# Low-part one-hots of an edge sort written in the counting pass and read again in the placing pass

**Trace summary.** How to read it: one execution, slowest core, us unless ns; L and a number is a source line. 1 busy time by engine, 2 the same in 40 slices (tenths; PEclk the granted TensorE clock), 3 DMA queues, 4 the chain that set the end, 5 groups by cost and what they waited for, 6 DMA issues and landing times.

```text
span 2145.7 us, 35382 instructions
## 1 busy us (share of the span) xinstructions
PE 1449.9 (68%) x8172; PEld 1079.0 (50%) x8172; DVE 1484.4 (69%) x4938; ACT 1103.7 (51%) x2948; POOL 1150.1 (54%) x1076
## 2 busy tenths in 40 slices
PE   7566648888888888864444432443333359999998
PEld 3455425555555655543333322443333347777776
DVE  8999957777777777754554445555555538888887
ACT  0788826666666666642333321111111139999998
POOL 2566653555555554325666647777777743333332
PEclk9767869999999999985555556667666679999999
DMA  4587733333333333211111112333333345555653
GB/s 118 216 304 292 300 98 93 102 105 99 97 100 105 106 99 97 80 36 38 41 39 41 41 36 58 59 59 59 60 59 59 55 125 196 204 196 200 203 194 132
DMA packets 134719, 246.68 MB, mean 115 GB/s; under 512 B 33639, under 2 KB 47721, under 8 KB 131734
## 3 DMA queue, kind: packets, MB, share of 16 engines
q1 hardware_dynamic: 94678, 195.17, 26.4%
q0 software_dynamic: 40000, 51.04, 12.1%
HBM read 118.15 MB, written 123.17 MB: 112 GB/s over the span
## 4 chain that ended last, share of the span: by engine, by line
PE 43%; DVE 20%; issue 17%; POOL 8%; ACT 8%; DMA 2%; DVEq 1%; ACTq 0%; POOLq 0%; SPq 0%
PE pb L1539 8%; PE pb L1532 8%; POOL xs_room L795 4%; PE pb L1400 4%; PE pb L1488 4%; POOL agg_tab L809 4%; PE pb L1513 3%; PE pb L1426 3%; PE pb L1412 3%; PE pb L1411 3%; DVE a_stat L916 2%; PE pb L1489 2%; PE pb L1525 2%; ACT ar L1595 2%; DVE ar L909 2%
## 5 line engine op out<-in xcount | busy, mean ns | idle before, releaser
L697 POOL DMA_INDIRECT xin<-in_x_dram,slots_a x200 | 225.6, 1128 | 267.8 <-issue 240.6
L1513 PE MATMUL pb<-msg,same 128*128 128x128 f32 x800 | 152.6, 378 | 282.6 <-DVE msg L1249 251.0
L1513 PEld LDWEIGHTS pb<-msg,same 128*128 128x128 f32 x800 | 148.1, 290 | 286.8 <-issue 286.8
L795 POOL DMA_INDIRECT xs_room<-x_tab,slots_d x200 | 195.7, 978 | 63.0 <-issue 61.2
L1539 PE MATMUL pb<-w2m,hid_room 128*128 128x128 f32 x1568 | 191.2, 275 | 0.8 <-DVE ar L1285 0.8
L1532 PE MATMUL pb<-agg,w1m 128*128 128x512 f32 x392 | 188.2, 603 | 1.3 <-ACT agg L1800 1.3
L1539 PEld LDWEIGHTS pb<-w2m,hid_room 128*128 128x128 f32 x1568 | 182.9, 192 | 1.5 <-DVE ar L1285 1.0
L809 POOL DMA_INDIRECT agg_tab<-xs_room,e_rows x100 | 157.6, 1576 | 38.4 <-issue 29.9
L1788 ACT COPY xs_room<-pb 128x512 f32<-128x512 f32 x25 | 14.6, 585 | 310.1 <-PE pb L1513 296.6
L1426 PE MATMUL pb<-w2g,xx_t 128*128 128x130 f32 x800 | 118.0, 292 | 72.2 <-issue 61.8
L1595 ACT ACTIVATE ar<-ar,a_bias,a_rstd 128x128 f32<-128x128 f32 x392 | 160.8, 482 | 0.2 <-DVE a_bias L928 0.2
(11 more groups left out here) (230 smaller groups left out, 3889.8 us busy)
## 6 DMA issues: line engine op xcount, KB each, us to landing
g_tab<-same SPq DMA_DIRECT2D x23, 1105.0 KB, 4.3
agg_tab<-same SPq DMA_DIRECT2D x29, 872.0 KB, 6.1
ax<-in_x_dram SPq DMA_DIRECT2D x98, 256.0 KB, 3.4
x_tab<-ar SPq DMA_DIRECT2D x98, 256.0 KB, 2.1
ar<-agg_tab SPq DMA_DIRECT2D x98, 256.0 KB, 2.9
out_dram<-xin SPq DMA_DIRECT2D x98, 256.0 KB, 2.4
ax<-x_tab SPq DMA_DIRECT2D x50, 256.0 KB, 2.7
ae<-x_tab SPq DMA_DIRECT2D x48, 256.0 KB, 2.7
```

Of the source, the lines that this page charges most:

```text
L697: gp.indirect_dma_start(out=rows[:, k, j], out_offset=None, in_=x, in_offset=bass.IndirectOffsetOnAxis(ap=slots_a[:, k, j, c:c + 1], axis= ...
L795: gp.indirect_dma_start(out=rows[:, k, j], out_offset=None, in_=x1_tab, in_offset=bass.IndirectOffsetOnAxis(ap=slots_d[:, k, j, c:c + 1], ...
L1513: last = te.matmul(pb[k][0:P, j * D:(j + 1) * D], same4[:, k, i, j * P:(j + 1) * P], msg2[:, i, 0:D], start=(i == 0), stop=(i == U - 1))
```

**Timings so far.**

| | before |
|---|---|
| time, median of 3 runs | 2145.08 us (2142.27 to 2147.43) |
| the profiled execution | 2147.46 us, span 2145.7 us |
| busy in the span | PE 1449.9 us, DVE 1484.4 us, ACT 1103.7 us, POOL 1150.1 us |
| 12 to 55 us (counting), 43 us | DVE 39.78 us busy, PE 39.18 us, ACT 1.07 us, PE clock 0.99 |
| 62 to 275 us (placing), 213 us | DVE 203.19 us busy, ACT 179.84 us, PE 132.11 us, POOL 130.48 us, PE clock 0.76, DMA share 0.77 |

**Computes.**

```python
def gat_layer(x, W, a, src, dst, n_nodes, concat):        # 8 heads, then one output layer
    h = x @ W
    score = (h @ a[:f])[src] + (h @ a[f:])[dst]
    edge_e = jnp.exp(-jax.nn.leaky_relu(score, ALPHA))
    rowsum = jax.ops.segment_sum(edge_e, src, num_segments=n_nodes)
    msg = jax.ops.segment_sum(edge_e[:, None] * h[dst], src, num_segments=n_nodes)
    h_prime = msg / (rowsum[:, None] + EPS)
    return jax.nn.elu(h_prime) if concat else h_prime
...
x = _layernorm(x + _L0_gnn_ref(x, edge_index, ...))               # rows without an edge: elu(x)
x = _layernorm(x + _L1_gnn_ref(x, edge_attr_128, ..., edge_index)) # masked messages, then a 2-layer MLP
return x
```

**Patch.** The counting pass writes the low one-hots of all 100 tiles into `xs_room` (seen as bf16, 100 x 256 values for each partition: its whole room), each tile at an address computed from the turn. The placing pass no longer builds them: its counting matmuls and its table reads take them from there, again at a computed address. The table read is written with `scalar_tensor_tensor` in place of `tensor_tensor_reduce`. The semaphore `hot_ready` goes. The scratch that stood in `xs_room` moves into three buffers that are first used later (`xin`, `hid_room`, `x1s`).

```diff
@@ -58,19 +58,23 @@
 
 
         xs_all = sb("xs_room", [P, T * D])
-        room = {"early": 0, "late": 0}
+        lows = xs_all[:].bitcast(BF16).rearrange("p (t l) -> p t l", l=LO)
+        xin = sb("xin", [P, 4, U, D])
+        hid_room = sb("hid_room", [128, 2, 2, G])
+        x1s = sb("x1s", [P, 2, U, D])
+        rooms = {"late": [xs_all[:], 0, T * D],
+                 "tables": [xin[:].rearrange("p w u d -> p (w u d)"), 0, 4 * U * D],
+                 "runs": [hid_room[:].rearrange("p w c e -> p (w c e)"), 0, 4 * G],
+                 "weights": [x1s[:].rearrange("p w u d -> p (w u d)"), 0, 2 * U * D]}
 
         def carve(when, rows, *shape):
             size = math.prod(shape)
-            at = room[when]
-            room[when] = at + size
-            assert at + size <= T * D
-            flat = xs_all[0:rows, at:at + size]
+            whole, at, full = rooms[when]
+            rooms[when][1] = at + size
+            assert at + size <= full
+            flat = whole[0:rows, at:at + size]
             names = "abcd"[:len(shape)]
             return flat.rearrange(f"p ({' '.join(names)}) -> p {' '.join(names)}", **dict(zip(names, shape))) if len(shape) > 1 else flat
-
-        def early(rows, *shape):
-            return carve("early", rows, *shape)
 
         def late(rows, *shape):
             return carve("late", rows, *shape)
@@ -118,11 +122,11 @@
         hot_t_ps = pb[2][:].bitcast(BF16)
         found = sb("found", [P, U, 2])
         junk = sb("junk", [P, 2, LO], BF16)
-        deg = early(HH, 2, LO)
-        cum = early(HH, 2, LO)
-        start_tab = early(HH, 2, LO)
-        run16 = early(HH, 2 * 2 * LO).bitcast(BF16).rearrange("p (w d h l) -> p w d h l", w=2, d=2, h=2)
-        junk2 = early(P, U * P).bitcast(BF16).rearrange("p (w e) -> p w e", w=2)
+        deg = carve("tables", HH, 2, LO)
+        cum = carve("tables", HH, 2, LO)
+        start_tab = carve("tables", HH, 2, LO)
+        run16 = carve("runs", HH, 2 * 2 * LO).bitcast(BF16).rearrange("p (w d h l) -> p w d h l", w=2, d=2, h=2)
+        junk2 = carve("tables", P, U * P).bitcast(BF16).rearrange("p (w e) -> p w e", w=2)
         rowsum = sb("rowsum", [HH, 2])
         base = sb("base", [HH, 2])
         pos_i = sb("pos_i", [P, U], I32)
@@ -141,7 +145,6 @@
         table_step = sem("table_step")
         bases_ready = sem("bases_ready")
         tables_ready = sem("tables_ready")
-        hot_ready = sem("hot_ready")
         apart_ready = sem("apart_ready")
         high_ready = sem("high_ready")
         hot_t_psum = sem("hot_t_psum")
@@ -176,8 +179,8 @@
         w1g = sb("w1g", [D, HEADS, FH])
         w2g = sb("w2g", [128, C2, D + 2])
         wa = sb("wa", [D, 2, HEADS])
-        wa_tmp = early(D, 2, HEADS, FH)
-        w2_tmp = early(128, 2, C2, D)
+        wa_tmp = carve("runs", D, 2, HEADS, FH)
+        w2_tmp = carve("weights", 128, 2, C2, D)
         a1b = sb("a1b", [D, HEADS, 2 * FH])
         a2b = sb("a2b", [128, 2 * D])
         w1m = sb("w1m", [D, 2, 128])
@@ -212,7 +215,6 @@
 
         slots_a = sb("slots_a", [P, 2, U, 2], I32)
         slots_c = sb("slots_c", [P, 2, U], I32)
-        xin = sb("xin", [P, 4, U, D])
         xs = xin[:, 0:2]
         xd = xin[:, 2:4]
         xt = sb("xt", [D, 2, G])
@@ -225,7 +227,6 @@
         carry_of = (carry[:], msg[:, 1].rearrange("p (u e) -> p u e", u=U))
         agg = sb("agg", [P, U, HEADS * FH + HEADS])
         rsum = sb("rsum", [P, U, HEADS])
-        hid_room = sb("hid_room", [128, 2, 2, G])
         hp = hid_room[:, 0]
         hex_ = hid_room[:, 1]
         xx_t = sb("xx_t", [128, C2, P])
@@ -280,7 +281,6 @@
         rs2 = sb("rs2", [P, 2, U])
         h2 = sb("h2", [P, U, D])
         hex2 = sb("hex2", [P, U, D])
-        x1s = sb("x1s", [P, 2, U, D])
         l2_stat = sb("l2_stat", [P, U, 6])
         l2_mom = sb("l2_mom", [P, 2, U, 2])
         l2_rs = sb("l2_rs", [P, 2, U])
@@ -438,6 +438,10 @@
 
             return not isinstance(n, int) or 0 <= n + ahead_by < CHUNKS
 
+        def low_of(tile):
+
+            return lows[:, ds(tile, 1)].rearrange("p o l -> p (o l)")
+
         block = ctx.enter_context(nc.Block())
 
         @block.sync
@@ -863,7 +867,7 @@
                 for j in range(U):
                     dve.wait_ge(count_hot_used, turn * U + (j + 1))
                     v.tensor_scalar(hot[:, 0, j, 0:HI], digits[:, 0:HI], digit[:, 0, ds(turn * U + j, 1)], None, ALU.is_equal)
-                    v.tensor_scalar(hot[:, 0, j, HI:], digits[:], digit[:, 1, ds(turn * U + j, 1)], None,
+                    v.tensor_scalar(low_of(turn * U + j), digits[:], digit[:, 1, ds(turn * U + j, 1)], None,
                                     ALU.is_equal).then_inc(count_hot_ready, 1)
             dve.wait_ge(degrees_ready, 1)
             v.tensor_copy(deg.rearrange("p h l -> p (h l)"), pb[0][0:HH, :]).then_inc(table_step, 1)
@@ -884,11 +888,6 @@
             dve.wait_ge(table_step, 6)
             v.tensor_tensor(start_tab, cum, deg, ALU.subtract).then_inc(tables_ready, 1)
 
-            def low_hots(turn, j, w):
-                last = v.tensor_scalar(hot[:, w, j, HI:], digits[:], digit[:, 1, ds(turn * U + j, 1)], None, ALU.is_equal)
-                if j == U - 1:
-                    last.then_inc(hot_ready, 1)
-
             def rank(turn, j):
                 dve.wait_ge(ranks_done, turn * U + (j + 1))
                 v.scalar_tensor_tensor(junk2[:, j % 2, 0:(j + 1) * P], pb[3][0:P, 0:(j + 1) * P],
@@ -898,8 +897,8 @@
             def read_run(turn, j, w):
                 dve.wait_ge(run_found, turn * U + (j + 1))
                 dve.wait_ge(run_used, turn * U + (U + j - 1))
-                v.tensor_tensor_reduce(out=junk[:, j % 2], in0=pb[4 + j][0:P, 0:LO], in1=hot[:, w, j, HI:], scale=1.0, scalar=0.0,
-                                       op0=ALU.mult, op1=ALU.add, accum_out=found[:, j, 0:1]).then_inc(run_used, 1)
+                v.scalar_tensor_tensor(junk[:, j % 2], pb[4 + j][0:P, 0:LO], 1.0, low_of(turn * U + j), ALU.mult, ALU.mult,
+                                       accum_out=found[:, j, 0:1]).then_inc(run_used, 1)
 
 
             def a_sum_of(c, w, i, slot, stored):
@@ -931,10 +930,6 @@
             def places(turn, nxt, use):
                 w = 0 if nxt is None else 1 - nxt
                 stored = TURNS // 2 if nxt is None else use - w
-                if nxt is not None:
-                    for j in range(U):
-                        low_hots(turn + 1, j, nxt)
-
                 dve.wait_ge(counted, turn + 1)
                 dve.wait_ge(run_split, turn + 1)
                 run = start_tab.rearrange("p h l -> p (h l)")
@@ -960,13 +955,9 @@
                 dve.wait_ge(move_free, turn + 1)
                 v.scalar_tensor_tensor(move_idx[:, w], tile_i[:], 1.0 - P * TS, pos128[:], ALU.mult, ALU.add).then_inc(move_ready, 1)
 
-            def first_hots(turn, w, use):
-                for j in range(U):
-                    low_hots(turn, j, w)
-
             dve.wait_ge(count_hot_used, T + U)
             dve.wait_ge(consts_ready, 2)
-            ahead_after_one(dve, first_hots, places)
+            ahead_after_one(dve, lambda turn, w, use: None, places)
             a_bias_of(TURNS, 0, 3)
 
 
@@ -1320,7 +1311,7 @@
                     pe.wait_ge(count_hot_ready, turn * U + (j + 1))
                     for h in range(2):
                         last = te.matmul(pb[0][0:HH, h * LO:(h + 1) * LO], hot[:, 0, j, h * HH:(h + 1) * HH],
-                                         hot[:, 0, j, HI:], start=False, stop=False)
+                                         low_of(turn * U + j), start=False, stop=False)
                     last.then_inc(count_hot_used, 1)
             te.matmul(pb[0][0:HH, :], zero[0:1, 0:HH], ones[0:1, :], start=False, stop=True).then_inc(degrees_ready, 1)
             pe.wait_ge(table_step, 3)
@@ -1330,7 +1321,6 @@
 
             def places(turn, nxt, use):
                 w = 0 if nxt is None else 1 - nxt
-                pe.wait_ge(hot_ready, turn + 1)
                 pe.wait_ge(high_ready, turn * U + (U + 2))
                 pe.wait_ge(hot_t_ready, turn + 1)
                 for j in range(U):
@@ -1342,7 +1332,7 @@
                 for h in range(2):
                     for j in range(U):
                         last = te.matmul(pb[0][0:HH, h * LO:(h + 1) * LO], hot[:, w, j, h * HH:(h + 1) * HH],
-                                         hot[:, w, j, HI:], start=(j == 0), stop=(j == U - 1))
+                                         low_of(turn * U + j), start=(j == 0), stop=(j == U - 1))
                 last.then_inc(counted, 1)
 
                 pe.wait_ge(ranks_done, turn * U + 2)
```

**Estimate beforehand.** The prediction took the placing pass as bound by VectorE's order together with the chain through the store of two turns earlier. 2145 - 8 (placing) + 1 (counting addresses) = 2138 us, likely between 2128 and 2147.

**Outcome.** About level: a run takes 0.28% more time than it did.

| | before | after |
|---|---|---|
| median of 20 runs each | 2143.99 us (2139.01 to 2147.56) | 2149.15 us (2147.16 to 2154.57) |
| ratio after/before | | 1.0028, 95% interval 1.0021 to 1.0035 |
| profiled execution, span | 2145.7 us | 2148.7 us |
| counting pass ends (histogram copied) | 53.9 us | 57.9 us |
| first to last table update (24 turns of placing) | 62.6 to 264.6: 202.0 us | 65.8 to 272.4: 206.6 us |

The account below looks back on a forecast made before the run.

Parts of the forecast that it names:

- VectorE has next to no idle time and sets most of the order: Placing pass: VectorE is almost always busy and mostly sets the pace; if it alone decided, the change would save 15 us.
- the table read becomes dearer by 0.06 us each: Placing pass: four table reads per turn go from 0.42 to 0.48 us each, giving back 0.24 us per turn.
- the chain through the store of two turns earlier: Placing pass: table update to the layer norm's addition through the buffer's store, 9.1 us untouched; two turns go from 16.95 to 16.3.
- VectorE's part behind the layer norm's addition, 7.85 us: Placing pass: the stretch from the layer norm's addition to the table update, 7.85 us, the only part said to shrink.
- the 0.64 us that VectorE is spared: Placing pass, per turn: 0.88 us of one-hots removed, less 0.24 us for dearer table reads, about 0.64 us net.
- 1 us covers the computed addresses of the counting pass: Counting pass: write and reading matmuls get computed addresses; queue steps of 0.05 us lie partly on the chain, 1 us allowed.
- The slow case of the forecast: Counting pass: two or three address steps in each of 100 tiles, 0.13 us each, 13 us against 8 gained: 2150 us.
- the 8 us of gain in placing: Placing pass: 12 pairs of turns, each 0.64 us shorter, about 8 us less, the rest becoming waits for the store.

**Why the forecast was wrong.**

**The main cause.** The kernel was forecast 6 to 7 us faster, 2138 us, and measured 0.28% slower, 2149.15 us against 2143.99. The placing pass was paced by a loop through GpSimd, not by VectorE or the store. In each turn GpSimd makes four scatters and then a subtraction of two SBUF operands; VectorE's position sum, an addition of two SBUF operands, does not get through beside that subtraction and ends 0.02 to 0.04 us behind it in each of the 23 turns in which they meet; the next index, and so the next scatters, come after the sum. Taking the one-hots out made VectorE reach the sum earlier and wait longer in it: 1280 ns on average against 629. With nothing changed but that sum, written as a reduction over one SBUF operand, the changed kernel took 2136.98 us and its placing pass 192.5 us in place of 206.6; the same edit took the unchanged kernel to 2136.66 us and from 202.0 to 194.9 us. The Trainium skill states such a rule in "SBUF — State Buffer", section "Who interferes with whom": a VectorE instruction with two SBUF inputs contends with a GpSimd instruction that reads SBUF, and the order of issue decides which of the two is blocked. The trace agrees on the first part: 1.27 us beside the subtraction with two SBUF operands, 0.16 us beside it as a reduction over one. On the order it doesn't show as much: the sum of 1.27 us began 0.08 us ahead of the subtraction, while the scatter before it still ran, and it was the sum that waited.

**Why slower and not the same.** Two terms, both measured.
- The counting pass costs 3.3 us more: it ends at 57.9 us, and at 54.6 us in the kernel before with only the position sum edited, which begins it at the same time. (The profile of the kernel before shows 53.9 us, but it had begun 0.7 us earlier.) With the computed addresses in the counting pass alone, and the placing pass as before, it also ends at 57.9 us and the kernel takes 2147.39 us, 0.13% above the kernel before. A turn of four tiles takes 1.80 us for 1.67: on VectorE's queue the register instruction ahead of each low one-hot takes 99 ns in place of 64, and 4 x 0.035 = 0.14 us. That it is this instruction is read from the rows; no run changes it alone.
- The placing pass takes 4.6 us longer. The layer norm's additions, of two SBUF tensors as well, now fall on the second scatter of a turn in another phase: it took 0.97 and 1.12 us in alternating turns before and takes 1.06 to 1.48 us after. From 85 to 262 us the scatters average 1043 ns against 1001, 4 x 0.042 = 0.17 us per turn, 4.0 us over 24 turns. They lie on the loop. Taken apart on GpSimd, 20 turns on average, a turn was 8.44 us and is 8.66: four scatters 3.98 and 4.18, the gaps between them 0.91 in both, the subtraction 1.17 in both, and from its end to the next scatter 2.35 and 2.38. With the second of these additions cut to 8 columns the average over the sort fell from 1052 to 988 ns and the pass to 198.8 us; that run also saves VectorE 0.5 us per turn, so not all of its gain need be the scatters'.

Against them stand 0.8 us gained between the two passes, where four one-hots less are built.

**Point by point.**
- "VectorE has next to no idle time and sets most of the order": wrong. The trace counts an instruction that is held as busy. Of the 629 ns of the position sum before, some 0.47 us was waiting, since the same sum takes 0.16 us where no subtraction runs beside it. With nothing but the sum made a reduction, the changed kernel's VectorE is busy for 156.1 of the 180 us from 85 to 265, against 166.3.
- That the table read becomes dearer by 0.06 us each: wrong, 419 ns against 420. The ranking instruction of the same width, from which I took 0.48 us, was not a measure for it.
- That the chain through the store of two turns earlier leaves 16.3 us per two turns: not the first limit. As the change was made, two turns took 17.2 us (206.6 / 12). Once the sum is no longer held, the wait for the store is 13.7 us from 85 to 265 us, and 192.5 / 12 = 16.04 us go to two turns, near the 16.3; that the store then sets the pace is not tested by a run.
- That VectorE's part behind the layer norm's addition, 7.85 us, shrinks by the 0.64 us that VectorE is spared: this is the step that failed. That part was taken for VectorE's own work. It held the position sum, whose end is set by GpSimd's subtraction, so what VectorE was spared became 0.65 us more of waiting in the sum, and I did not ask why 128x4 values take 0.6 us where other instructions of that shape take 0.15.
- That 1 us covers the computed addresses of the counting pass: 3.3 us measured. The slow case of the forecast named VectorE's address steps in each counting tile and 13 us: the right place, at 0.035 us per tile and not 0.13. Its 2150 us lies close to the 2149.15 measured, but by luck: it still counted the 8 us of gain in placing, where 4.6 us were lost.

What the change is worth once the sum is not held is about nothing: with the sum as a reduction in both, the placing pass is 2.4 us shorter, the counting pass 3.3 us longer, and 0.8 us come back between them, 2136.98 against 2136.66 us.

What stays open: no run separates, within the placing pass, the computed addresses, the new form of the table read and the one-hots that are gone. Why the layer norm's additions, with two SBUF operands too, keep their 0.69 us when they begin inside a scatter, while a position sum that began inside one waited on (1.88 us at 86.90 after), isn't shown. The first layer is 585 to 590 us long in the six profiles with the same code, so single spans say little below some 4 us.

**What to carry to other kernels.**

Busy time is no proof of work: look in the groups for an instruction that is dear for its shape, and in the timeline for an end that always falls together with the end of an instruction on another engine; here the chain of waits calls it "issue". Where VectorE and GpSimd both work from SBUF, look at such an instruction in the loop before taking work away elsewhere. Here a reduction over one SBUF operand (0.16 us) and an instruction with one operand in PSUM (0.42 us) ran freely beside GpSimd's subtraction, while a plain shift of one SBUF operand was held like the sum (0.42 to 1.10 us for 0.15), so the other form has to be measured. And a computed address in a short loop is to be priced on the queue of the engine that leads: here 0.035 us for each one-hot on VectorE's, 0.14 us for four tiles. A chain that names another engine there is worth checking against the wait in the code.

**What the runs showed of the hardware that I had not expected.**

- An indirect scatter on GpSimd is held by a VectorE addition of two SBUF tensors that is already running: 1.45 us in place of 0.97, and with the addition cut to 8 columns all 100 scatters average 988 ns instead of 1052.
- Instructions of VectorE with one operand in PSUM and one in SBUF (the table read, 0.42 us at 184.01 inside a subtraction from 183.84 to 185.01) run beside GpSimd unhindered.
- A VectorE shift of 128x4 integers, with one SBUF operand, is held by GpSimd's subtraction: 0.43 us at 176.82, ending 0.04 us behind it, in place of 0.15.
- A placing pass with more VectorE work was shorter: with four one-hots more per turn it took 202.1 us, without them 206.6. The additions met the second scatter of a turn in another phase: it averaged 1.05 us with them and 1.25 without.
